# GpSimd normalises half A's pieces inside attention, and fewer scatters stand between the last batch's selections

## The diff under test

GpSimd makes a piece alone, in four passes behind the selections of h = 3 to 6: x times rstd, plus nmr to float16 rows, plus nmr in float32, and the difference. ScalarE's `prepare` goes. In the last batch a scatter stands behind five selections only (h = 0 to 4), and no low half among them; the two low halves and the other scatters of half A go behind the selections, with the rstd after the scatter of k = 9.

```diff
@@ f0_pool, second feed-forward
-                for k in range(HALF_T // 2, HALF_T):
+                p1_low_rows(g, n, HALF_C)
+                p1_low_rows(g, n, HALF_C + 1)
+                for k in range(5, HALF_T):
                     f0_scatter(g, n, k)
-                ln_pool(g, s, PARTS - 1)
+                    if k == 9:
+                        ln_pool(g, s, PARTS - 1)
                 p1_low_rows(g, n, CHUNKS - 2)
                 p1_low_rows(g, n, CHUNKS - 1)
@@
-        WINDOW_AT, PREPARE_AT = 3, 5
+        WINDOW_AT, PREPARE_AT, SCATTERS_INSIDE = 3, 3, 5
@@ at_pe, early_turn
-                pe.wait_ge(S("ea_lo"), i + 1)
+                pe.wait_ge(S("ea_pool"), 4 * i + 4)
@@ at_act
-            def prepare(i):
-                act.wait_ge(S("ea_nmr"), i // (PIECES // 2) + 1)
-                if i > 1:
-
-                    act.wait_ge(S("ea_lo"), i - 1)
-                for k in (2 * i, 2 * i + 1):
-                    act.activation(xn[:, 1, k % 4, :], X[:, k, :], ACT.Identity, bias=nmr[:, k:k + 1], scale=rstd[:, k:k + 1])
-                for k in (2 * i, 2 * i + 1):
-                    ins = act.activation(rows[:, k, 0:P], X[:, k, :], ACT.Identity, bias=nmr[:, k:k + 1], scale=rstd[:, k:k + 1])
-                ins.then_inc(S("ea_xn"), 1)
@@ at_act, step
-                    i = prepared(b, h)
-                    if i is not None:
-                        prepare(i)
@@ at_pool, others
-                elif prepared(b + 1, h - 1) is not None:
-                    i = prepared(b + 1, h - 1)
-                    g.wait_ge(S("ea_xn"), i + 1)
-                    g.tensor_tensor(rows[:, 2 * i:2 * i + 2, P:2 * P], xn[:, 1, 2 * (i % 2):2 * (i % 2) + 2, :], rows[:, 2 * i:2 * i + 2, 0:P],
-                                    ALU.subtract).then_inc(S("ea_lo"), 1)
-                elif b == BATCH - 1:
+                elif 0 <= b + 1 - PREPARE_FROM < PIECES and PREPARE_AT <= h < PREPARE_AT + 4:
+                    prepare(b + 1 - PREPARE_FROM, h - PREPARE_AT)
+                elif b == BATCH - 1 and h < SCATTERS_INSIDE:
                     if h == 0:
                         g.wait_ge(S("f0_pos"), 3)
-                        g.wait_ge(S("ea_lo"), PIECES)
+                        g.wait_ge(S("ea_pool"), 4 * PIECES)
                     f0_scatter(g, 1, h)
-                    if h in (4, 6):
-                        p1_low_rows(g, 1, HALF_C + (h - 4) // 2)
+
+            def prepare(i, part):
+                tiles = slice(2 * i, 2 * i + 2)
+                x2, hi2, lo2 = xn[:, 1, 0:2, :], rows[:, tiles, 0:P], rows[:, tiles, P:2 * P]
+
+                def wide(a):
+                    return a[:, tiles].unsqueeze(2).broadcast_to([P, 2, P])
+
+                if part == 0:
+                    g.wait_ge(S("ea_nmr"), i // (PIECES // 2) + 1)
+                if i or part:
+                    g.wait_ge(S("ea_pool"), 4 * i + part)
+                if part == 0:
+                    g.tensor_tensor(x2, X[:, tiles, :], wide(rstd), ALU.mult).then_inc(S("ea_pool"), 1)
+                elif part == 1:
+                    g.tensor_tensor(hi2, x2, wide(nmr), ALU.add).then_inc(S("ea_pool"), 1)
+                elif part == 2:
+                    g.tensor_tensor(x2, x2, wide(nmr), ALU.add).then_inc(S("ea_pool"), 1)
+                else:
+                    g.tensor_tensor(lo2, x2, hi2, ALU.subtract).then_inc(S("ea_pool"), 1)
```

More of the change, by code:

```diff
@@ L1300, in macaron @@
         PREPARE_FROM, WINDOW_FROM, PIECES = 6, 7, BATCH // 2
-        WINDOW_AT, PREPARE_AT = 3, 5
+        WINDOW_AT, PREPARE_AT, SCATTERS_INSIDE = 3, 3, 5
         def window(b, h):
             return b - WINDOW_FROM if h == WINDOW_AT and 0 <= b - WINDOW_FROM < PIECES else None
-        def prepared(b, h):
-            return b - PREPARE_FROM if h == PREPARE_AT and 0 <= b - PREPARE_FROM < PIECES else None
         def piece_x(i, part):
```

## The computation

```python
x = x + 0.5 * _L0_ffn_ref(_layernorm(x), ...)   # 8 experts, the best one per token
x = x + _L0_attn_ref(_layernorm(x), ...)        # causal softmax attention
x = x + 0.5 * _L0_ffn_ref(_layernorm(x), ...)   # its layernorm is what the change moves
x = x + 0.5 * _L1_ffn_ref(_layernorm(x), ...)
x = x + _L1_attn_ref(_layernorm(x), ...)
x = x + 0.5 * _L1_ffn_ref(_layernorm(x), ...)

def _layernorm(x, axis=-1, eps=1e-05):
    m = jnp.mean(x, axis=axis, keepdims=True)
    v = jnp.var(x, axis=axis, keepdims=True)
    return (x - m) / jnp.sqrt(v + eps)
```

## Baseline

| what | before |
|---|---|
| time, median of 3 runs | 1354.09 us (1354.0 to 1354.96) |
| profiled execution: time, span | 1357.48 us, 1355.7 us |
| mean granted TensorE clock | 0.949 |
| busy share PE, DVE, ACT, POOL | 85%, 75%, 52%, 50% |

### One profiled run, no edit

How to read it: one execution, slowest core, us unless ns; L and a number is a source line. 1 busy time by engine, 2 the same in 40 slices (tenths; PEclk the granted TensorE clock), 3 DMA queues, 4 the chain that set the end, 5 groups by cost and what they waited for, 6 DMA issues and landing times.

```text
span 1355.7 us, 27551 instructions
## 1 busy us (share of the span) xinstructions
PE 1152.2 (85%) x9496; PEld 685.6 (51%) x9496; DVE 1021.1 (75%) x2476; ACT 710.8 (52%) x1248; POOL 678.7 (50%) x825
## 2 busy tenths in 40 slices
PE   1169985888988888749995889999999999999998
PEld 1157763555655555437773335444554445545443
DVE  6755655787877878355555988888988988888885
ACT  3233442554666665323333556757667576666665
POOL 5750331653433333551151985656665566565664
PEclk9999995898999999559997999999999999999999
DMA  8232320000000000024121633423433334434354
GB/s 252 93 110 64 89 70 1 24 10 2 2 1 1 2 2 1 20 76 116 33 57 43 143 117 106 120 103 108 119 118 111 109 110 121 109 114 114 131 137 107
DMA packets 90753, 107.35 MB, mean 79 GB/s; under 512 B 13806, under 2 KB 54512, under 8 KB 89980
## 3 DMA queue, kind: packets, MB, share of 16 engines
q1 hardware_dynamic: 85944, 93.51, 23.7%
q0 software_dynamic: 4096, 8.40, 2.3%
q10 hardware_dynamic: 580, 3.68, 0.9%
HBM read 88.76 MB, written 16.78 MB: 78 GB/s over the span
## 4 chain that ended last, share of the span: by engine, by line
PE 55%; DVE 24%; issue 9%; ACT 6%; POOL 5%; SPq 0%; DMA 0%; POOLq 0%; DVEq 0%; ACTq 0%
PE PS L1129 5%; PE PS L1131 5%; PE PS L1130 5%; PE PS L639 3%; PE PS L627 3%; DVE R L1268 2%; PE PS L1152 2%; PE PS L1154 2%; PE PS L1153 2%; PE PS L623 2%; DVE R L1666 2%; PE PS L1459 2%; PE PS L629 2%; PE PS L641 2%; DVE PS L1256 2%
## 5 line engine op out<-in xcount | busy, mean ns | idle before, releaser
L1209 POOL TENSOR_TENSOR R<-R 128x512 f16<-128x512 f32 x256 | 297.0, 1161 | 209.1 <-ACT R L1194 208.6
L1194 ACT ACTIVATE R<-R 128x512 f16<-128x512 f32 x256 | 160.6, 627 | 152.5 <-DVE R L1268 151.6
L1256 DVE SCALAR_TENSOR_TENSOR PS<-PS,R 128x512 f32<-128x512 f32 x256 | 177.1, 692 | 69.9 <-PE PS L1131 47.7
L1268 DVE TENSOR_TENSOR R<-PS,R 128x512 f32<-128x512 f32 x256 | 174.3, 681 | 8.1 <-POOL R L1209 5.0
L1188 ACT ACTIVATE R<-PS 128x512 f32<-128x512 f32 x256 | 150.5, 588 | 54.8 <-PE PS L1131 53.2
L1570 ACT ACTIVATE R<-PS 128x768 f32<-128x768 f32 x128 | 103.4, 808 | 51.1 <-PE PS L1429 49.3
L694 ACT ACTIVATE R<-PS 128x512 f32<-128x512 f32 x96 | 57.3, 597 | 134.1 <-PE PS L629 120.6
L538 POOL DMA_INDIRECT R<-sorted_y,pos x64 | 63.3, 989 | 126.4 <-DMA sorted_y<-R 112.1
L1819 POOL TENSOR_TENSOR carrier<-minus_half 128x1 f32<-128x1 f32 x128 | 26.8, 209 | 192.2 <-ACT R L1570 191.7
L1129 PE MATMUL PS<-XH,wu_hi 128*128 128x512 f16 x256 | 97.7, 382 | 21.4 <-DVE R L1268 21.1
L735 DVE CAST R<-R 128x512 f16<-128x512 f32 x96 | 43.4, 452 | 95.5 <-PE PS L641 88.5
(11 more groups left out here) (308 smaller groups left out, 3191.7 us busy)
## 6 DMA issues: line engine op xcount, KB each, us to landing
R<-routed SPq DMA_DIRECT2D x512, 128.0 KB, 3.0
R<-sorted_x SPq DMA_DIRECT2D x12, 512.0 KB, 5.5
sorted_y<-R SPq DMA_DIRECT2D x24, 256.0 KB, 2.3
R<-in_w SPq DMA_DIRECT2D x2, 2048.0 KB, 8.2
sorted_x<-zeros SPq DMA_DIRECT2D x12, 256.0 KB, 4.8
X<-in_x SPq DMA_DIRECT2D x4, 512.0 KB, 5.0
out<-X SPq DMA_DIRECT2D x8, 256.0 KB, 3.1
sorted_x<-R,pos POOLq DMA_INDIRECT x64, 2.2
```

The lines of the kernel that those rows point to most:

```text
L1194: act.activation(h_hi[:, (u - 1) % H_BUF, :], t2[:, (u - 1) % 2, :], ACT.Copy).then_inc(S("f1_hi"), 1)
L1209: g.tensor_tensor(h_lo[:, u % H_BUF, :], t2[:, u % 2, :], h_hi[:, u % H_BUF, :], ALU.subtract).then_inc(S("f1_lo"), 1)
L1256: v.scalar_tensor_tensor(PS[:, 2 + b, :], PS[:, 2 + b, :], INV_A, gate[:, u % G_BUF, :], ALU.mult, ALU.mult)\
L1268: v.tensor_tensor(t2[:, b, :], PS[:, 2 + b, :], w_rows[:, u % W_BUF, :], ALU.mult).then_inc(S("f1_t2"), 1)
```

## Timing with the edit

Run time went up by 1.7%.

| what | before | after |
|---|---|---|
| time, median | 1354.77 us (1354.0 to 1355.95, 5 runs) | 1381.23 us (1372.11 to 1382.73, 5 runs) |
| ratio of after to before, 95% interval | | 1.0167 (1.0146 to 1.0189) |
| profiled execution: time, span | 1357.48, 1355.7 us | 1372.11, 1370.4 us |
| mean granted TensorE clock, profiled execution | 0.949 | 0.941 |

The changed kernel is slower: by 1.7% by the ratio, by 26.5 us (2.0%) by the two medians. Its profiled execution is the shortest of its five runs; the other four have a mean granted clock of 0.931 to 0.938 and take 1375.5 to 1382.7 us.

What follows compares the result with a forecast made beforehand. The prediction took ScalarE's passes to bound steps 6 to 13, VectorE right behind, and GpSimd's work to delay the tail's last selection. 1354.1 - 1.6 (steps) - 2.5 (tail) = 1350.0 us, between 1347.3 and 1353.2.

Steps and rivals of the forecast that it cites:

- ScalarE's passes on the chain with VectorE right behind: Attention steps 6 to 13: chain through ScalarE's passes 7.13 us, VectorE's own 6.83; removal worth at most about 0.3 us a step.
- The added GpSimd passes can lengthen VectorE's copies somewhat: Attention steps 6 to 13: three more GpSimd passes slow VectorE, leaving 0.2 us gained a step, eight times: 1.6 us.
- strongest way to the other side: VectorE's chain stretches 0.6 us a step, losing 2.4 us; late scatters undo the tail: 1356.9 us; slower by over 0.2%: 0.08.
- a late tail: After attention's last batch: later scatters hold back the first rows by 3.5 us, undoing the tail's gain; 0.4 us lost.
- the tail: Last batch's end: selection follows the last exponential without two scatters and a low half, about 3.1 us earlier; 2.5 us net.
- the first rows might come late: Tail: last scatter ends near 589, and with a load of sorted rows between it fits barely; 0.6 us taken off.
- TensorE's start at 597.77 us before was set by the first rows: Behind the tail: first transposed rows wanted at 597.77 us before, at 594.7 us after the change.
- The feed-forward work behind the tail: Feed-forward after attention's tail: starts earlier and keeps its length; no separate gain counted.

## Looking back

### Why the prediction was wrong

The forecast was 1350.0 us, 4.1 us faster; the change made the kernel about 1.7% slower.

The main cause, shown by the runs: with ScalarE's normalising passes gone, the exponential of h = 6, the selection behind it and GpSimd's low half behind that come earlier, and now lie on VectorE's normalise of a later batch. Each of its two instructions takes 0.76 us in place of 0.34, the wait of TensorE for VectorE reaches 1.4 us, and behind five of the eight waits TensorE runs at half its clock for several microseconds. The eight steps concerned went from 161.7 to 181.4 us in the traces. With the normalise moved behind the last maximum alone the kernel took 1354.7 us, with GpSimd's passes started a half step earlier alone 1350.8 us, with ScalarE's passes put back as idle work 1353.4 us: three ways to change which of the two engines comes first or to part them, and each takes the loss away (the kernel before took 1356.3 us beside the first two, 1356.2 us beside the third).

Step by step:

- The prediction had ScalarE's passes on the chain with VectorE right behind, so that taking them away is worth about 0.3 us a step at most. Right: TensorE's waits for ScalarE went, and the next wait is for VectorE. With GpSimd's passes moved clear the steps fell from 20.40 to 20.14 us.
- "The added GpSimd passes can lengthen VectorE's copies somewhat", counted with 0.1 us a step. This step failed, in its size and in the pass that it blamed. VectorE's two normalises alone grew by 0.84 us a step. What held them was no added pass: they ran beside the low half, which GpSimd made before too, and beside the selections in front of it and behind it. Freeing ScalarE moved them; the added passes at h = 3 to 5 had ended 2.5 us before the normalise began.
- The prediction's strongest way to the other side counted 0.3 us lost a step by such stretching, and came to 1356.9 us with a late tail. The stretching was named, but neither this sum nor the forecast had a term for TensorE's clock. With TensorE kept busy by idle matmuls during the wait, and VectorE's normalises as long as in the changed kernel (0.76 us), the kernel took 1362.0 us, 0.4% over before, where the change made 1.7%. So about 17 us of the loss are TensorE's clock by the ratios (21 by the medians, 12.5 in the profiled executions). What stays is 3.3 to 7.2 us by the interval of that ratio, and VectorE's lateness less what the tail gives lies in it: 7.1 us in the traces less the 3.2 us of the next point are 3.9 us.
- For the tail the prediction counted 3.1 us gained, as the last selection need not wait for two scatters and a low half, less 0.6 us because the first rows might come late: 2.5 us. The tail changed alone gave 3.2 us (1353.1 against 1356.3 us), so the net was near, but partly by luck. The 3.1 us came. The divides of the last two batches came 4.6 us closer in the trace (19.2 in place of 23.8 us), since the matmuls behind the selection took 1.99 us in place of 3.65 as well: their clock was 0.92 in place of 0.50, for which the prediction had no term, and which two other kernels with the same tail, those with the normalise later and with GpSimd's passes earlier, did not get (3.65 and 3.64 us at 0.50). The deduction was of the wrong kind, and so was the reading that TensorE's start at 597.77 us before was set by the first rows: in both kernels TensorE started 0.1 us after VectorE's expert table, and the rows were in time. What was lost instead were 2.4 us, as VectorE's comparison of two routing tiles took 2.7 us in place of 0.3, held by the two low halves that GpSimd now makes in that moment.
- The feed-forward work behind the tail was to start earlier and keep its length. It started 15.0 us later (612.73 against 597.77 us); the length held, as that shift and the span's 14.7 us agree within 0.3 us.

That VectorE is held beside GpSimd agrees with the Trainium skill, SBUF — State Buffer, section "Who interferes with whom": the two engines share one pair of ports to SBUF, which an instruction holds until its end, so that the other blocks in full; of VectorE's instructions it concerns copies and tensor_scalar in their fast modes, and those with two inputs in SBUF. Both kinds are in this trace: the normalise (tensor_scalar) went from 0.34 to 0.76 us, the comparison (two SBUF inputs) from 0.29 to 2.68 us, while the reduction out of PSUM stayed at 0.68 us. That the ports are what holds them, and that the normalise runs in such a mode, no run here shows; the runs show that the two engines' order decides.

### What to carry to other kernels

When a pass is taken off an engine, look not only at who is next on the chain, but at what the freed engine releases earlier and what that will lie on: here a selection and a low half came about a microsecond earlier against VectorE's work, and lay on its normalise. Lay GpSimd's elementwise passes beside VectorE's reads of PSUM, and VectorE's SBUF-only work where GpSimd is idle; the same eight steps took 181.4 or 159.7 us by one half step of that order. And where TensorE's longest wait in a step grows, here from 1.0 to 1.4 us, price its clock too; filling the wait with idle matmuls shows what it costs.

### What the runs showed of the hardware

- A VectorE instruction that is held by GpSimd shows as a long instruction, not as idle time before it: the normalise has 759 ns and 0.0 us of idle time before it. A mean that differs from the same shape elsewhere is the sign.
- In these traces the one that comes second is the long one: in the kernel before, the normalise began 0.34 us ahead of the selection and took 0.59 us for both instructions, and the selection 0.75 us; in the changed kernel the selection began first and took 0.64 us, and the normalise 1.44 us. With ScalarE's passes put back as idle work the first order came back, and 0.59 and 0.75 us with it.
- TensorE's clock fell to 0.50 behind some waits and not behind others like them: of the eight waits for VectorE, six lasted 1.44 us and four of these had a fall behind them, two lasted 1.14 us and one of these had. The runs of one kernel spread with it, from 1372.1 us at a mean granted clock of 0.941 to 1382.7 us at 0.931. With the wait filled no step of the profiled execution had a fall, and the ten runs lay between 1358.2 and 1365.1 us. The Trainium skill, TensorE: Matmul & The Clock Gate, section "HAM oscillation — how this bites in real kernels", describes a kernel whose clock falls in every round, behind a wait for DMA in each; this trace agrees in that the clock falls and rises again with rounds of waits, but here it fell in five rounds of eight.
